# Splitting the expert mix of a GNN and MoE layer between VectorE and TensorE

## The chip, the cores and the metric

One core of a Trainium2 chip runs the whole program. The metric is the device time of one execution in microseconds (us); the figure for a kernel is the median of its runs.

## What is computed

A graph with 12,500 nodes of width 256 passes through a two-layer GCN with batch norm, and then through four experts (dense feed-forward layers) whose outputs are mixed by gates. The gates come from a graph attention: per node a normalised sum over its edges, a layer norm, the two best of four scores, and a softmax over those two. The last stage computes the gates from the attention sums and mixes:

```python
scores = _layernorm(agg, ln_gamma, ln_beta).reshape(M, HEADS, NUM_EXPERTS).mean(1)
topk_s, topk_i = jax.lax.top_k(scores, TOP_K)        # 2 of 4
w = jax.nn.softmax(topk_s, axis=-1)
for ei in range(NUM_EXPERTS):
    g = jnp.where(topk_i == ei, w, 0.0).sum(-1)
    hh = jax.nn.gelu(x @ W1[ei] + b1[ei], approximate=False)
    out = out + g[..., None] * (hh @ W2[ei] + b2[ei])
# and around it: x = x + out
```

All of it is float32.

## The kernel before

The nodes lie in 98 blocks of 128, one node to a partition. An earlier stage (attend) has written the four experts' outputs of all nodes to memory (made, 1,024 floats per node) and the attention sums to a table (places); an all-engine barrier lies between it and the last stage (combine). In combine, GpSimd gathers each block's row of sums by one indirect DMA (tiled), SyncE loads pairs of blocks of made and of x2 into 16 slots (y, res), VectorE computes the gates and then adds the four gated experts to res in place, two instructions per expert and pair, and ScalarE takes the root and the exponential for the gates and issues the store of each finished pair. The gates are made in two parts of 49 blocks: gather all of a part, compute its gates, mix its pairs, then the next part. A slot is loaded again when its store has landed, so the mix sets when loads start. ps is the program's whole PSUM, 8 banks, which combine doesn't use.

Of the kernel before, what the change touches and what calls it, by code (L numbers as in the profile page):

```python
# [19 lines left out]
ACT = mybir.ActivationFunctionType  # L20
AX = mybir.AxisListType

P = 128
N = 12500
D = 256
NW = (N + P - 1) // P
# [6 lines left out]
NE = 4  # L33
# [1760 lines left out]
CHUNKS = SC // CW  # L1794
DEEP = 3
XT = 2
GATE_SPLIT = NW // 2


def begins_at(k):  # L1800
# [378 lines left out]


HELD = 16


def combine(nc, c, places, place, b_gat, ln_gamma, ln_beta, x2, made, out):


    parts = ((0, GATE_SPLIT), (GATE_SPLIT, NW))
    most = max(b - a for a, b in parts)
    pairs_of = NW // XT
    with ExitStack() as ctx:  # L2190
        def sb(name, shape, dt=F32):
            return ctx.enter_context(nc.sbuf_tensor("g_" + name, shape, dt))
# [15 lines left out]
        gap_all = sb("gap", [P, most, NE])  # L2208
        y = sb("y", [P, HELD, XT, NE, D])
        res = sb("res", [P, HELD, XT, D])  # L2210
        s_w, s_dve, s_ask, s_root, s_e, s_x, s_use, s_done = (sem(x) for x in ("w", "dve", "ask", "root", "e", "x", "use", "done"))
        s_tiled = [sem("tiled0"), sem("tiled1")]
        s_in = [sem(f"in{k}") for k in range(HELD)]
        s_out = [sem(f"out{k}") for k in range(HELD)]
        with nc.Block() as block:
            @block.gpsimd
            def _(pool):
                for n, (lo, hi) in enumerate(parts):
                    for w in range(lo, hi):
                        nc.gpsimd.indirect_dma_start(  # L2220
                            out=tiled[:, w, :], out_offset=None, in_=places,
                            in_offset=bass.IndirectOffsetOnAxis(ap=place[:, w:w + 1], axis=0)).then_inc(s_tiled[n], 16)

            @block.sync
            def _(sp):
                for n, v in enumerate((b_gat, ln_gamma, ln_beta)):
                    sp.dma_start(vecs[:, n, :], v.rearrange("(a h) -> a h", a=1).to_broadcast([P, HG])).then_inc(s_w, 16)
                for k in range(pairs_of):
# [4 lines left out]
                                 made[k * XT * P:(k + 1) * XT * P, :].rearrange("(t p) d -> p t d", p=P)).then_inc(s_in[s], 16)  # L2233
                    sp.dma_start(res[:, s, :, :], node_rows(x2, k * XT, XT)).then_inc(s_in[s], 16)

            @block.scalar
            def _(act):
                def store(k):
                    s = k % HELD
                    act.wait_ge(s_done, k + 1)  # L2240
                    if k < pairs_of - 1:
                        act.dma_start(node_rows(out, k * XT, XT), res[:, s, :, :]).then_inc(s_out[s], 16)
                    else:
                        act.dma_start(out[k * XT * P:(NW - 1) * P, :], res[:, s, 0, :]).then_inc(s_out[s], 16)
                        act.dma_start(out[(NW - 1) * P:N, :], res[0:LASTROWS, s, 1, :]).then_inc(s_out[s], 16)
                k = 0
                for n, (lo, hi) in enumerate(parts):
                    act.wait_ge(s_ask, n + 1)
                    nc.scalar.activation(root_all[:, 0:hi - lo], two_all[:, 0:hi - lo], ACT.Sqrt).then_inc(s_root, 1)
                    act.wait_ge(s_e, n + 1)  # L2250
                    nc.scalar.activation(gates[:, lo:hi, :], gap_all[:, 0:hi - lo, :], ACT.Exp).then_inc(s_x, 1)
                    while (k + 1) * XT <= hi:
                        store(k)
                        k += 1
                for s in range(HELD):
                    uses = (pairs_of - s + HELD - 1) // HELD
                    act.wait_ge(s_out[s], 16 * uses + (16 if s == (pairs_of - 1) % HELD else 0))

            @block.vector
            def _(dve):  # L2260
                me = Steps(dve, s_dve)
                v = nc.vector

                def gates_of(n, lo, hi):

                    W = hi - lo
                    den, agg, sq, one, two = den_all[:, 0:W, :], agg_all[:, 0:W, :], sq_all[:, 0:W, :], one_all[:, 0:W], two_all[:, 0:W]
                    root, inv, score, rank, gap = (root_all[:, 0:W], inv_all[:, 0:W], score_all[:, 0:W, :], rank_all[:, 0:W, :],
                                                   gap_all[:, 0:W, :])
                    sums, gate = tiled[:, lo:hi, :], gates[:, lo:hi, :]  # L2270

                    def spread(x, m):
                        return x[:, :, None].to_broadcast([P, W, m])

                    def vec(m):
                        return vecs[:, m:m + 1, :].to_broadcast([P, W, HG])
                    dve.wait_ge(s_tiled[n], 16 * W)
                    me.link(v.tensor_scalar(den, sums[:, :, 0:HEADS], 1e-16, None, ALU.add))
                    me.link(v.reciprocal(den, den))  # L2279
                    me.link(v.tensor_tensor(agg.rearrange("p w (h e) -> p w h e", e=NE),  # L2280
                                            sums[:, :, HEADS:HEADS + HG].rearrange("p w (h e) -> p w h e", e=NE),
                                            den[:, :, :, None].to_broadcast([P, W, HEADS, NE]), ALU.mult))
                    dve.wait_ge(s_w, 48)
                    me.link(v.tensor_tensor(agg, agg, vec(0), ALU.add))  # L2284

                    me.link(v.tensor_reduce(one, agg, AX.X, ALU.add))
                    me.link(v.tensor_scalar(one, one, 1.0 / HG, None, ALU.mult))
                    me.link(v.tensor_tensor(agg, agg, spread(one, HG), ALU.subtract))  # L2288
                    me.link(v.tensor_tensor(sq, agg, agg, ALU.mult))  # L2289
                    me.link(v.tensor_reduce(two, sq, AX.X, ALU.add))  # L2290
                    me.link(v.tensor_scalar(two, two, 1.0 / HG, EPS, ALU.mult, ALU.add))
                    inverse_root(nc, dve, me, two, root, inv, s_ask, s_root, n + 1)
                    me.link(v.tensor_tensor(agg, agg, spread(two, HG), ALU.mult))  # L2293
                    me.link(v.tensor_tensor(agg, agg, vec(1), ALU.mult))  # L2294
                    me.link(v.tensor_tensor(agg, agg, vec(2), ALU.add))  # L2295

                    me.link(v.tensor_reduce(score, agg.rearrange("p w (h e) -> p w e h", e=NE), AX.X, ALU.add))  # L2297
                    me.link(v.tensor_scalar(score, score, 1.0 / HEADS, None, ALU.mult))

                    for e in range(NE):  # L2300
                        others = [j for j in range(NE) if j != e]
                        for m, j in enumerate(others):
                            op = ALU.is_ge if j < e else ALU.is_gt
                            to = rank[:, :, e] if m == 0 else one
                            me.link(v.tensor_tensor(to, score[:, :, j], score[:, :, e], op))  # L2305
                            if m:
                                me.link(v.tensor_tensor(rank[:, :, e], rank[:, :, e], one, ALU.add))  # L2307
                    me.link(v.tensor_reduce(two, score, AX.X, ALU.max))
                    me.link(v.tensor_tensor(gap, score, spread(two, NE), ALU.subtract))
                    dve.sem_inc(s_e)  # L2310
                    dve.wait_ge(s_x, n + 1)
                    me.link(v.tensor_scalar(rank, rank, 1.5, None, ALU.is_lt))
                    me.link(v.tensor_tensor(gate, gate, rank, ALU.mult))
                    me.link(v.tensor_reduce(one, gate, AX.X, ALU.add))
                    me.link(v.reciprocal(one, one))
                    me.link(v.tensor_tensor(gate, gate, spread(one, NE), ALU.mult))

                def mix(k):

                    s = k % HELD  # L2320
                    dve.wait_ge(s_in[s], 32 * (k // HELD + 1))
                    for e in range(NE):
                        if e:
                            dve.wait_ge(s_use, k * NE + e)
                        for t in range(XT):
                            w = k * XT + t
                            m = v.scalar_tensor_tensor(res[:, s, t, :], y[:, s, t, e, :], gates[:, w, e:e + 1], res[:, s, t, :],  # L2327
                                                       ALU.mult, ALU.add)
                        m.then_inc(s_use, 1)
                    dve.wait_ge(s_use, (k + 1) * NE)  # L2330
                    dve.sem_inc(s_done)
                k = 0
                for n, (lo, hi) in enumerate(parts):
                    gates_of(n, lo, hi)
                    while (k + 1) * XT <= hi:
                        mix(k)
                        k += 1


def gnn_ffn(nc, x, src, dst, gW1, gb1, gW2, gb2, ggamma, gbeta, wgat, att_src, att_dst, b_gat, ln_gamma, ln_beta,  # L2340
# [15 lines left out]
    with ExitStack() as ctx:  # L2356
# [42 lines left out]
        place = sb("place", [P, NW], U32)  # L2399
        attend(nc, c, ps, rows3, ffn_idx, same, ends, hist, places, place, xn, fW1, fb1, fW2, fb2, made)  # L2400
        c["sems"].give_back()
        combine(nc, c, places, place, b_gat, ln_gamma, ln_beta, x2, made, out)


# [20 lines left out]
```

## Time and profile before

| what | value |
|---|---|
| time, median of 3 runs (lowest to highest) | 6437.08 us (6425.11 to 6441.11) |
| the profiled execution: its own time / its span | 6419.6 us / 6417.6 us |
| busy in the whole span: TensorE / VectorE / ScalarE / GpSimd | 64% / 53% / 9% / 67% |
| the last stage: first gather to the end of the span | 6119.7 to 6417.6 us |
| the last stage: wait of VectorE for its first gathers | 75.2 us |
| the last stage: the slots' loads, waiting for stores | 160.9 us |

The span is what the profiler recorded of one execution. Busy shares are averages over stages with different limits; for the last stage, its own rows count. TensorE has no instruction in it before the change.

### The profile page before, as it was taken

What the parts mean: (1) busy time and instruction counts of PE and PEld (TensorE: products, weight loads), DVE (VectorE), ACT (ScalarE), POOL (GpSimd) and SP (SyncE); (2) the same over time, 40 slices, a digit from 0 to 9 for tenths busy, and PEclk for the clock granted to TensorE, in tenths of its full rate; (3) what the DMA queues carried; (4) which work ended last, traced back from release to release, by engine and by line L of the source; (5) the groups of instructions that cost most, each with busy time, mean ns of one, the idle gap of its engine ahead of it and who ended that gap; (6) DMA issues with size and microseconds to landing.
All of it is one profiled execution on the core that took longest, in us unless ns stands there. A gap on an engine that the chain in (4) does not pass through costs nothing. (4 is left out here: it accounts for less than half of the span.)

```text
span 6417.6 us, 69082 instructions
## 1 busy us (share of the span) xinstructions
PE 4114.6 (64%) x15903; PEld 3190.1 (50%) x15904; DVE 3390.1 (53%) x6770; ACT 567.8 (9%) x1348; POOL 4330.1 (67%) x4488
## 2 busy tenths in 40 slices
PE   0355555555665585556565666667789999999700
PEld 0134444444444464444444444445778888888600
DVE  4666555566655565566566666666712222222249
ACT  2000000000000010000000000001522222222200
POOL 6577777777777716777777777772077777777660
PEclk9977778888777897787778877888599999999855
DMA  3333333333333333333333333333622222222266
GB/s 112 118 109 103 103 104 105 103 104 103 104 112 104 105 93 105 105 105 105 105 105 105 105 105 105 105 105 85 201 77 67 67 59 67 75 64 61 62 244 252
DMA packets 361483, 677.19 MB, mean 106 GB/s; under 512 B 93645, under 2 KB 230612, under 8 KB 359873
## 3 DMA queue, kind: packets, MB, share of 16 engines
q0 software_dynamic: 193216, 430.42, 24.0%
q1 hardware_dynamic: 152298, 214.48, 9.9%
q10 hardware_dynamic: 15798, 30.41, 1.2%
q8 instruction: 60, 0.98, 0.1%
q14 instruction: 111, 0.90, 0.0%
HBM read 543.84 MB, written 132.75 MB: 105 GB/s over the span
## 5 line engine op out<-in xcount | busy, mean ns | idle before, releaser
L951 POOL DMA_INDIRECT v_got<-rows,gnn_idx x1568 | 1482.4, 945 | 629.0 <-issue 477.3
L951 POOL DMA_INDIRECT u_got<-rows,gnn_idx x1568 | 1514.3, 966 | 477.5 <-issue 477.5
L1366 PE MATMUL ps<-u_got,u_hot 128*128 x3328 | 1147.3, 506 | 834.0 <-issue 326.9
L1084 PE MATMUL ps<-v_got,v_hot 128*128 x3328 | 1135.8, 502 | 728.4 <-SPq L963 398.1
L1366 PEld LDWEIGHTS ps<-u_got,u_hot 128*128 128x128 f32 x3328 | 800.1, 252 | 1175.8 <-issue 1036.7
L1877 POOL DMA_INDIRECT a_got<-rows,ffn_idx x1122 | 1080.4, 963 | 341.9 <-issue 341.9
L1084 PEld LDWEIGHTS ps<-v_got,v_hot 128*128 128x128 f32 x3328 | 791.7, 249 | 998.1 <-issue 861.7
L1176 DVE TENSOR_TENSOR Z<-Z,ps 128x256 f32 x1664 | 698.5, 420 | 813.9 <-PE ps L1366 630.8
L1054 DVE TENSOR_TENSOR Z<-Z,ps 128x256 f32 x1664 | 698.8, 420 | 742.9 <-PE ps L1084 559.2
L1980 PE MATMUL ps<-a_xt,a_w 128*128 128x256 f32 x3136 | 703.4, 380 | 8.4 <-DMA a_b2r<-in_L_ffn_b 8.4
L1991 PE MATMUL ps<-a_w,a_hid 128*128 128x256 f32 x3136 | 700.8, 379 | 0.0
L2130 DVE TENSOR_TENSOR a_y<-ps,a_b2r 128x512 f32<-128x512 f32 x196 | 135.5, 691 | 1069.9 <-PE ps L1991 986.6
L1980 PEld LDWEIGHTS ps<-a_xt,a_w 128*128 128x128 f32 x3136 | 593.7, 191 | 87.9 <-DMA a_b2r<-in_L_ffn_b 8.8
L1991 PEld LDWEIGHTS ps<-a_w,a_hid 128*128 128x128 f32 x3136 | 595.8, 190 | 81.0
L1932 ACT ACTIVATE a_hid<-ps,a_b1c 128x256 f32<-128x256 f32 x784 | 327.4, 470 | 1026.3 <-PE ps L1980 1026.2
L1159 DVE TENSOR_TENSOR u_hot<-ps,gnn_lo 128x512 f32<-128x512 f32 x416 | 283.8, 683 | 3.1 <-ACT ps L1390 1.2
L1024 DVE TENSOR_TENSOR v_hot<-ps,gnn_lo 128x512 f32<-128x512 f32 x416 | 282.9, 680 | 3.4 <-ACT ps L1009 3.4
L1723 ACT ACTIVATE b_sq<-Z 128x512 f32<-128x512 f32 x49 | 30.5, 629 | 2035.9 <-DVE Z L1694 2023.7
L1868 POOL IOTA a_node_i<- 128x98 int32 x1 | 0.2, 211 | 271.0 <-POOLq L122 271.0
L2327 DVE SCALAR_TENSOR_TENSOR g_res<-g_y,g_gates,g_res 128x256 f32<-128x256 f32 x392 | 172.9, 482 | 12.2
L1039 DVE TENSOR_TENSOR v_hot_lo<-ps,dst_lo 128x640 bf16<-128x640 f32 x208 | 169.9, 817 | 0.0
L650 POOL DMA_INDIRECT d_near<-in_dst,d_row_i x98 | 117.2, 1196 | 59.4 <-DVEq L693 29.9
(396 smaller groups left out, 2463.0 us busy)
## 6 DMA issues: line engine op xcount, KB each, us to landing
made<-a_y SPq DMA_DIRECT2D x49, 1024.0 KB, 4.6
g_y<-made SPq DMA_DIRECT2D x49, 1024.0 KB, 8.4
u_got<-rows,gnn_idx POOLq DMA_INDIRECT x1568, 2.7
v_got<-rows,gnn_idx POOLq DMA_INDIRECT x1568, 2.7
a_got<-rows,ffn_idx POOLq DMA_INDIRECT x1122
places<-a_rows ACTq DMA_DIRECT2D x11, 1224.0 KB, 5.7
rows<-Z SPq DMA_DIRECT2D x7, 1792.0 KB, 12.2
rows<-Z SPq DMA_DIRECT2D x49, 256.0 KB, 2.2
```

The source lines that it names most:

```text
L951: nc.gpsimd.indirect_dma_start(out=got[:, g % SLOTS * QT + j, :], out_offset=None, in_=table, in_offset=bass.IndirectOffsetOnAxis(ap=idx[: ...
L1024: nc.vector.tensor_tensor(hot[:, s % 4, :, :], steps[:, None, :].to_broadcast([P, QT, P]), lo_f[:, bass.ds(k * QT, QT), None].to_broadcast ...
L1054: nc.vector.tensor_tensor(z, z, part[:, s % 2, j:j + 1, :], ALU.add).then_inc(s_add, 1)
L1084: m = nc.tensor.matmul(part[:, s % 2, j, :], hot[:, s % 4, j, :], got[:, bass.ds(slots[j], 1), :], start=True, stop=True)
L1159: v.tensor_tensor(hot[:, k % 4, :, :], steps[:, None, :].to_broadcast([P, QT, P]), lo_f[:, k * QT:(k + 1) * QT, None].to_broadcast([P, QT, ...
L1176: v.tensor_tensor(z, z, part[:, k % 2, j:j + 1, :], ALU.add).then_inc(s_add, 1)
L1366: m = nc.tensor.matmul(part[:, k % 2, j, :], hot[:, k % 4, j, :], got[:, bass.ds(slots[j], 1), :], start=True, stop=True)
L1877: nc.gpsimd.indirect_dma_start(out=got[:, k % DEEP, j, :], out_offset=None, in_=table, in_offset=bass.IndirectOffsetOnAxis(ap=idx[:, at:at ...
L1932: m = nc.scalar.activation(hid[:, e % 2, f, :, :], up[:, g, a, :, :], ACT.Gelu, bias=b1c[:, e, f:f + 1])
L1980: m = nc.tensor.matmul(up[:, g, a, :, :], w1[:, e, q, f * P:(f + 1) * P], xt[:, s, q, :, :], start=(q == 0), stop=(q == KC - 1))
L1991: m = nc.tensor.matmul(yp[:, e % 2, t, :], hid[:, e % 2, f, t, :], w2[:, e, f, :], start=(f == 0), stop=(f == FC - 1))
L2327: m = v.scalar_tensor_tensor(res[:, s, t, :], y[:, s, t, e, :], gates[:, w, e:e + 1], res[:, s, t, :], ALU.mult, ALU.add)
```

## The change

The gates are made in three parts, of 18, 36 and 44 blocks. Pairs with an even number are mixed by VectorE as before. For a pair with an odd number ScalarE writes eight 128x128 diagonal matrices (identity times the gate of each partition, two blocks times four experts, two sets of buffers), TensorE adds up in PSUM identity times res and the four products of a diagonal and an expert's output (five matmuls per block, 256 columns, float32), and ScalarE copies the PSUM bank back to res and issues the store. Four PSUM banks take turns. ScalarE writes the diagonals of the next odd pair before it drains the last one.

```diff
--- before.py
+++ after.py
@@ -1794,7 +1794,6 @@
 CHUNKS = SC // CW
 DEEP = 3
 XT = 2
-GATE_SPLIT = NW // 2
 
 
 def begins_at(k):
@@ -2179,14 +2178,18 @@
 
 
 HELD = 16
-
-
-def combine(nc, c, places, place, b_gat, ln_gamma, ln_beta, x2, made, out):
-
-
-    parts = ((0, GATE_SPLIT), (GATE_SPLIT, NW))
-    most = max(b - a for a, b in parts)
+PARTS = ((0, 18), (18, 54), (54, NW))
+BANKS = 4
+
+
+def combine(nc, c, ps, places, place, b_gat, ln_gamma, ln_beta, x2, made, out):
+
+
+    most = max(b - a for a, b in PARTS)
     pairs_of = NW // XT
+    part_of = [n for n, (lo, hi) in enumerate(PARTS) for k in range(lo // XT, hi // XT)]
+    by_pe = [k for k in range(pairs_of) if k % 2]
+    by_dve = [k for k in range(pairs_of) if not k % 2]
     with ExitStack() as ctx:
         def sb(name, shape, dt=F32):
             return ctx.enter_context(nc.sbuf_tensor("g_" + name, shape, dt))
@@ -2208,14 +2211,17 @@
         gap_all = sb("gap", [P, most, NE])
         y = sb("y", [P, HELD, XT, NE, D])
         res = sb("res", [P, HELD, XT, D])
+        diag = sb("diag", [P, 2, XT, NE, P])
+        mixed = ps[:, 0:BANKS, :].rearrange("p b (t d) -> p b t d", t=XT)
         s_w, s_dve, s_ask, s_root, s_e, s_x, s_use, s_done = (sem(x) for x in ("w", "dve", "ask", "root", "e", "x", "use", "done"))
-        s_tiled = [sem("tiled0"), sem("tiled1")]
+        s_gates, s_diag, s_mix, s_drain = (sem(x) for x in ("gates", "diag", "mix", "drain"))
+        s_tiled = [sem(f"tiled{n}") for n in range(len(PARTS))]
         s_in = [sem(f"in{k}") for k in range(HELD)]
         s_out = [sem(f"out{k}") for k in range(HELD)]
         with nc.Block() as block:
             @block.gpsimd
             def _(pool):
-                for n, (lo, hi) in enumerate(parts):
+                for n, (lo, hi) in enumerate(PARTS):
                     for w in range(lo, hi):
                         nc.gpsimd.indirect_dma_start(
                             out=tiled[:, w, :], out_offset=None, in_=places,
@@ -2233,25 +2239,69 @@
                                  made[k * XT * P:(k + 1) * XT * P, :].rearrange("(t p) d -> p t d", p=P)).then_inc(s_in[s], 16)
                     sp.dma_start(res[:, s, :, :], node_rows(x2, k * XT, XT)).then_inc(s_in[s], 16)
 
+            @block.tensor
+            def _(pe):
+                for i, k in enumerate(by_pe):
+                    s = k % HELD
+                    pe.wait_ge(s_in[s], 32 * (k // HELD + 1))
+                    if i >= BANKS:
+                        pe.wait_ge(s_drain, i - BANKS + 1)
+                    for t in range(XT):
+                        nc.tensor.matmul(mixed[:, i % BANKS, t, :], c["ident"][:, :], res[:, s, t, :], start=True, stop=False)
+                        if t == 0:
+                            pe.wait_ge(s_diag, i + 1)
+                        for e in range(NE):
+                            m = nc.tensor.matmul(mixed[:, i % BANKS, t, :], diag[:, i % 2, t, e, :], y[:, s, t, e, :],
+                                                 start=False, stop=(e == NE - 1))
+                    m.then_inc(s_mix, 1)
+
             @block.scalar
             def _(act):
                 def store(k):
                     s = k % HELD
-                    act.wait_ge(s_done, k + 1)
                     if k < pairs_of - 1:
                         act.dma_start(node_rows(out, k * XT, XT), res[:, s, :, :]).then_inc(s_out[s], 16)
                     else:
                         act.dma_start(out[k * XT * P:(NW - 1) * P, :], res[:, s, 0, :]).then_inc(s_out[s], 16)
                         act.dma_start(out[(NW - 1) * P:N, :], res[0:LASTROWS, s, 1, :]).then_inc(s_out[s], 16)
-                k = 0
-                for n, (lo, hi) in enumerate(parts):
+
+                def weights(i):
+
+                    k = by_pe[i]
+                    act.wait_ge(s_gates, part_of[k] + 1)
+                    if i >= 2:
+                        act.wait_ge(s_mix, i - 1)
+                    for t in range(XT):
+                        for e in range(NE):
+                            m = nc.scalar.activation(diag[:, i % 2, t, e, :], c["ident"][:, :], ACT.Copy,
+                                                     scale=gates[:, k * XT + t, e:e + 1])
+                    m.then_inc(s_diag, 1)
+
+                def drain(i):
+
+                    k = by_pe[i]
+                    act.wait_ge(s_mix, i + 1)
+                    nc.scalar.copy(res[:, k % HELD, :, :], mixed[:, i % BANKS, :, :]).then_inc(s_drain, 1)
+                    act.wait_ge(s_drain, i + 1)
+                    store(k)
+                left = []
+                for n, (lo, hi) in enumerate(PARTS):
                     act.wait_ge(s_ask, n + 1)
                     nc.scalar.activation(root_all[:, 0:hi - lo], two_all[:, 0:hi - lo], ACT.Sqrt).then_inc(s_root, 1)
                     act.wait_ge(s_e, n + 1)
                     nc.scalar.activation(gates[:, lo:hi, :], gap_all[:, 0:hi - lo, :], ACT.Exp).then_inc(s_x, 1)
-                    while (k + 1) * XT <= hi:
-                        store(k)
-                        k += 1
+                    for k in range(lo // XT, hi // XT):
+                        if k % 2:
+                            i = k // 2
+                            weights(i)
+                            left.append(i)
+                            if len(left) > 1:
+                                drain(left.pop(0))
+                        else:
+                            act.wait_ge(s_done, k // 2 + 1)
+                            store(k)
+                for i in left:
+                    drain(i)
                 for s in range(HELD):
                     uses = (pairs_of - s + HELD - 1) // HELD
                     act.wait_ge(s_out[s], 16 * uses + (16 if s == (pairs_of - 1) % HELD else 0))
@@ -2317,24 +2367,24 @@
 
                 def mix(k):
 
-                    s = k % HELD
+                    s, i = k % HELD, k // 2
                     dve.wait_ge(s_in[s], 32 * (k // HELD + 1))
                     for e in range(NE):
                         if e:
-                            dve.wait_ge(s_use, k * NE + e)
+                            dve.wait_ge(s_use, i * NE + e)
                         for t in range(XT):
                             w = k * XT + t
                             m = v.scalar_tensor_tensor(res[:, s, t, :], y[:, s, t, e, :], gates[:, w, e:e + 1], res[:, s, t, :],
                                                        ALU.mult, ALU.add)
                         m.then_inc(s_use, 1)
-                    dve.wait_ge(s_use, (k + 1) * NE)
+                    dve.wait_ge(s_use, (i + 1) * NE)
                     dve.sem_inc(s_done)
-                k = 0
-                for n, (lo, hi) in enumerate(parts):
+                for n, (lo, hi) in enumerate(PARTS):
                     gates_of(n, lo, hi)
-                    while (k + 1) * XT <= hi:
-                        mix(k)
-                        k += 1
+                    dve.sem_inc(s_gates)
+                    for k in by_dve:
+                        if part_of[k] == n:
+                            mix(k)
 
 
 def gnn_ffn(nc, x, src, dst, gW1, gb1, gW2, gb2, ggamma, gbeta, wgat, att_src, att_dst, b_gat, ln_gamma, ln_beta,
@@ -2399,7 +2449,7 @@
         place = sb("place", [P, NW], U32)
         attend(nc, c, ps, rows3, ffn_idx, same, ends, hist, places, place, xn, fW1, fb1, fW2, fb2, made)
         c["sems"].give_back()
-        combine(nc, c, places, place, b_gat, ln_gamma, ln_beta, x2, made, out)
+        combine(nc, c, ps, places, place, b_gat, ln_gamma, ln_beta, x2, made, out)
 
 
 # ---- launch: one core; inputs and outputs as the reference has them ----
```

## Rows read from the trace of the kernel before

**Rows 1.** VectorE in order of time, 6285 to 6330 us: start, length, instruction.

```profile
6284.86 11.81 DVE L2327 SCALAR_TENSOR_TENSOR g_res<-g_y,g_gates,g_res 128x256 f32<-128x256 f32 x25
6296.82 0.36 DVE L2278 TENSOR_SCALAR g_den<-g_tiled 128x196 f32<-128x196 f32 x1
...
6320.65 9.36 DVE L2327 SCALAR_TENSOR_TENSOR g_res<-g_y,g_gates,g_res 128x256 f32<-128x256 f32 x20
```

**Rows 2.** Groups, 6020 to 6420 us: count, busy us, mean ns, idle before, releaser.

```profile
L2220 POOL DMA_INDIRECT g_tiled<-places,place x98 | 95.3, 973 | 41.1 <-issue 29.6 <-PEq L2215 11.5
...
L1991 PE MATMUL ps<-a_w,a_hid 128*128 128x256 f32 x84 | 18.8, 379 | 0.0
...
L2006 PE MATMUL ps<-ident,a_tail 128*20 128x128 f32 x3 | 0.8, 409 | 46.9 <-DVEq L2153 46.9
L2251 ACT ACTIVATE g_gates<-g_gap 128x196 f32<-128x196 f32 x2 | 0.7, 366 | 23.2 <-DVEq L2310 23.2
```

**Rows 3.** Busy time by engine in one stretch: PE, PEld, DVE, ACT, POOL, clock, DMA.

```profile
6240.00:6297.00 57.00, 0.00 (x0) 0.00 (x0) 53.05 (x122) 0.00 (x0) 3.71 (x4) 0.50 1.05 405
```

## The prediction

> The change acts only on the last stage, 6119.7 to 6417.6 us of the span, which VectorE bounds once its first gathers are in: 49 pairs of eight instructions at 0.47 us, 3.8 us a pair, and two gate sets of 23.8 us each [rows 1]. Gathers come every 1.25 us (973 ns busy and the issue gap) [rows 2], so the first part's 49 land near 6182.
>
> After the change 18 gathers suffice: they land near 6145, and the smaller gate set, an estimate of 15 us, ends near 6160. Five VectorE pairs take 19 us; part two's gathers land near 6189, its gates end near 6209. From there ScalarE, not VectorE, should set the pace. For each odd pair it writes eight diagonals, each below the 0.37 us of a 128x196 activation [rows 2], together about 2.8, drains a bank (estimated 0.7), issues two stores (0.4 each, like the load issues) and waits on semaphores: about 5 us. TensorE needs ten matmuls, 3.8 us at the 379 ns of the high clock, but about 8.2 us at the low one, where 128 columns took 409 ns [rows 2]; the clock stands at 0.50 when the stage begins [rows 3], so each part starts slowly, some 5 us lost. Part two: nine odd pairs, 50 us, to 6259; its last gates then end near 6273. Part three: eleven odd pairs, 60 us, and 6 for the last drain and store: 6339 to 6345. DMA has about 76 MB to move; at 405 GB/s [rows 3] that is 190 us from 6120, so it stays just behind. The sum is about 73 us off the span.
>
> If TensorE stayed at the low clock throughout, 20 pairs at 8.2 us would end near 6393, time 6412. The strongest way to slower: diagonals, low-clock matmuls and drain not overlapping, about 12.5 us a pair, so that 20 of them end near 6479, time about 6498.
>
> I forecast 6364 us, 6336 to 6408; faster 0.94, same 0.03, slower 0.03.

## The result, and the profile after

The time fell from 6437.27 to 6360.76 us (medians of 4 runs each), a ratio of 0.988 (95% interval 0.9862 to 0.9899), 76.5 us less. The forecast was 6364.

| | before | after |
|---|---|---|
| span of the profiled execution | 6417.6 us | 6346.1 us |
| first gather of the last stage | 6119.7 us | 6126.6 us |
| length of the last stage | 297.9 us | 219.5 us |
| VectorE's waits for gathers | 75.2 us, once | 54.2 us, three waits |
| loads' wait for stores (SyncE's queue, within the stage) | 160.9 us | 44.3 us |

The stage lost 78.4 us. It began 6.8 us later than before, which is no work of the change: the code ahead of it is the same, and in the seven profiled executions of this study the stage began anywhere from 6119.7 to 6135.2 us. So below, a kernel's stage length (first gather to the end of the span) is compared, beside its timed median. A stage length is that of one execution, for the change the fastest of its four (6348.0 us, the others 6359.4 to 6362.7), so differences of 1 or 2 us between stages are not read as effects.

VectorE after the change, in order of time (start, length, instruction; in brackets the idle time before it and what ended it). These answer to [rows 1]:

```profile
6168.84 18.83 DVE L2377 SCALAR_TENSOR_TENSOR g_res<-g_y,g_gates,g_res 128x256 f32<-128x256 f32 x40 [0.17 <-DVE g_gates L2366]
6198.82 0.23 DVE L2328 TENSOR_SCALAR g_den<-g_tiled 128x144 f32<-128x144 f32 x1 [11.15 <-DMA g_tiled<-places,place]
...
6219.06 30.31 DVE L2377 SCALAR_TENSOR_TENSOR g_res<-g_y,g_gates,g_res 128x256 f32<-128x256 f32 x64
...
6279.13 22.52 DVE L2377 SCALAR_TENSOR_TENSOR g_res<-g_y,g_gates,g_res 128x256 f32<-128x256 f32 x48
6303.99 3.63 DVE L2377 SCALAR_TENSOR_TENSOR g_res<-g_y,g_gates,g_res 128x256 f32<-128x256 f32 x8 [2.35 <-DMA g_res<-x]
6313.57 3.63 DVE L2377 SCALAR_TENSOR_TENSOR g_res<-g_y,g_gates,g_res 128x256 f32<-128x256 f32 x8 [5.94 <-DMA g_res<-x]
...
6338.06 3.63 DVE L2377 SCALAR_TENSOR_TENSOR g_res<-g_y,g_gates,g_res 128x256 f32<-128x256 f32 x8 [4.03 <-DMA g_res<-x]
```

A pair costs VectorE 3.8 us as before, but mixing starts 42 us into the stage (6168.8 less 6126.6) and VectorE has 25 pairs instead of 49. Its last five pairs each wait for their load.

The groups of the stage (mean ns of one, idle time before, releaser), beside [rows 2]:

```profile
L2254 PE MATMUL ps<-g_y,g_diag 128*128 128x256 f32 x384 | 100.4, 408 | 83.6 <-ACT g_diag L2276 83.6
L2226 POOL DMA_INDIRECT g_tiled<-places,place x98 | 95.4, 974 | 41.1 <-issue 29.6 <-POOLq L122 11.5
...
L2276 ACT ACTIVATE g_diag<-ident,g_gates 128x128 f32<-128x128 f32 x192 | 58.7, 388 | 43.8 <-DVEq L2381 29.3 <-issue 10.8 <-DVEq L2384 3.8
...
L2284 ACT COPY g_res<-ps 128x512 f32<-128x512 f32 x24 | 13.9, 580 | 16.3 <-PE ps L2254 10.8 <-issue 5.4
```

24 odd pairs have 192 products of a diagonal and an expert, and the trace has 384 matmul records for them: one float32 matmul is two records. TensorE in order of time at the start of part two (one block is 8 records of products and 2 of identity):

```profile
6221.51 3.78 PE L2254 MATMUL ps<-g_y,g_diag 128*128 128x256 f32 x8 [25.61 <-ACT g_diag L2276]
6225.08 0.90 PE L2250 MATMUL ps<-g_res,ident 128*128 128x256 f32 x2
6225.82 1.89 PE L2254 MATMUL ps<-g_y,g_diag 128*128 128x256 f32 x8
6227.55 0.59 PE L2250 MATMUL ps<-g_res,ident 128*128 128x256 f32 x2
6227.98 1.89 PE L2254 MATMUL ps<-g_y,g_diag 128*128 128x256 f32 x8
6229.70 0.59 PE L2250 MATMUL ps<-g_res,ident 128*128 128x256 f32 x2
```

The first block's four products take 3.78 us, all later ones of this part 1.89. Warm (at the high clock), a block starts every 2.16 us (6229.70 less 6227.55), a pair every 4.32. By stretch (busy us of PE, PEld, DVE, ACT, POOL; granted clock, DMA share, GB/s), beside [rows 3]:

```profile
6200.00:6219.00 19.00, 0.00 (x0) 0.00 (x0) 16.63 (x46) 1.84 (x3) 14.70 (x15) 0.50 0.92 332
6219.00:6225.00 6.00, 3.50 (x8) 2.86 (x9) 5.61 (x13) 4.62 (x15) 4.57 (x5) 0.50 0.32 98
6225.00:6260.00 35.00, 35.00 (x162) 30.72 (x161) 29.46 (x64) 23.02 (x68) 20.38 (x21) 0.99 1.00 366
6260.00:6279.00 19.00, 2.67 (x13) 2.01 (x11) 16.73 (x44) 2.68 (x4) 0.00 (x0) 0.68 1.05 403
...
6300.00:6320.00 20.00, 19.10 (x89) 16.48 (x87) 8.66 (x20) 13.15 (x41) 0.00 (x0) 1.00 1.05 401
```

TensorE has no gap in part two. While the second gates are made (6198.8 to 6219.1) no pair is stored, so no slot comes free, and SyncE's queue waits for 18.3 us:

```profile
SPq L2238 <- DMA out<-g_res: 44.3, 6, 18.3
...
6203.70 2.32 SPq L2240 DMA_DIRECT2D g_res<-x  x1
6224.37 0.36 SPq L2238 DMA_DIRECT2D g_y<-made  x1
```

The first line is the queue's waits for stores (us in all, times, longest), the others are the last issue before that wait and the first behind it. From 6246 on the transfers run at 402 GB/s to 6320, also while the third gates are made, and the last load lands at 6338. The chain that ended last tells the same; from 6245 to 6324 it is SyncE's queue issuing loads, one behind the other:

```profile
6232.46 1.73 PE ps L2254 x8
6234.61 1.74 PE ps L2254 x8
6236.99 8.07 DMA out<-g_res
6245.49 1.32 SPq L2240
...
6318.89 3.88 SPq L2240
6322.81 1.22 SPq L2238
6324.08 13.96 DMA g_res<-x
6338.06 0.89 DVE g_res L2377 x2
```

### The profile page after: what moved, and what is told of

Same layout as the page of the kernel before. It is cut to its first block and busy times, and to the rows that moved or that the text cites. A ratio compares the mean times of both kernels' runs of the same rounds, so it can differ in the third digit from the quotient of the medians.

```text
span 6346.1 us, 70139 instructions
## 1 busy us (share of the span) xinstructions
PE 4242.2 (67%) x16383; PEld 3296.1 (52%) x16384; DVE 3314.0 (52%) x6625; ACT 642.9 (10%) x1568; POOL 4331.8 (68%) x4488
```

## The experiments

Two questions were open. Which part of the change gave the time, the split of the mix or the three gate parts? And what sets the end now, the transfers (as the chain says) or TensorE with ScalarE (as the forecast said)?

| kernel | median, before beside it | ratio (95%) | stage |
|---|---|---|---|
| three parts alone | 6404.12, 6429.05 | 0.9961 (0.9947 to 0.9975) | 272.7 |
| split alone, two parts | 6381.13, 6429.05 | 0.9925 (0.9908 to 0.9941) | 246.6 |
| whole change, 17.3 MB less to load | 6336.80, 6429.05 | 0.9858 (0.9841 to 0.9874) | 206.1 |
| whole change, half of the odd pairs' mix | 6352.47, 6429.05 | 0.9879 (0.9862 to 0.9895) | 218.4 |
| whole change, early drain | 6353.16, 6432.34 | 0.9873 (0.9856 to 0.9889) | 221.1 |

**Three parts alone**, on the kernel before (with a third semaphore for the gathers, not shown):

```diff
-    parts = ((0, GATE_SPLIT), (GATE_SPLIT, NW))
+    parts = ((0, 18), (18, 54), (54, NW))
```

> Three gate parts alone; VectorE still mixes all 49 pairs. The stage (first gather to the end of the span) took 297.9 us before and 219.5 after the change. Theory (the split of the mix gives most): gates one start 27 us into the stage, 15 us long, then 9 pairs, gates 20, 18 pairs, gates 22, 22 pairs at 3.78 us each: 270 to 275 us, time about 6412. Rival (the early start by smaller gate parts gives most): 245 us or less, time below 6385.

Measured: 272.7 us, 25.2 less than before. VectorE in order of time, the starts of its gates and of its mixing:

```profile
6154.37 0.30 DVE L2278 TENSOR_SCALAR g_den<-g_tiled 128x72 f32<-128x72 f32 x1 [39.77 <-DMA g_tiled<-places,place]
...
6169.59 34.05 DVE L2327 SCALAR_TENSOR_TENSOR g_res<-g_y,g_gates,g_res 128x256 f32<-128x256 f32 x72
6203.79 0.23 DVE L2278 TENSOR_SCALAR g_den<-g_tiled 128x144 f32<-128x144 f32 x1
...
6292.42 0.25 DVE L2278 TENSOR_SCALAR g_den<-g_tiled 128x176 f32<-128x176 f32 x1
...
6314.66 82.93 DVE L2327 SCALAR_TENSOR_TENSOR g_res<-g_y,g_gates,g_res 128x256 f32<-128x256 f32 x176
```

It waits 39.8 us for its gathers instead of 75.2, 35 less, and pays 57.6 us for three sets of gates (15.2 + 20.1 + 22.2) instead of 47.8 for two, 9.8 more. That makes 25.6 us, beside 25.2 measured. It never waits for a load. The early start does not give most.

**The split alone**, the changed kernel with the old parts:

```diff
-PARTS = ((0, 18), (18, 54), (54, NW))
+PARTS = ((0, NW // 2), (NW // 2, NW))
```

> TensorE and ScalarE mix the odd pairs, but the gates are made in the two old parts of 49 blocks. Theory (the split of the mix gives most): first gates end 86 us into the stage, 12 odd pairs at 4.32 us and 7 for the cold start to 145, gates to 169, then 57 us and a tail of 5: 226 to 236 us, time about 6370. Rival (the early start gives most): 255 us or more, time above 6395.

Measured: 246.6 us, 51.3 less than before, between the two ranges. The split is the larger part, but the expectation left the transfers out: all 16 slots are loaded early, and then the queues have next to nothing to do until the first stores, in this stretch 23 GB/s:

```profile
6205.00:6224.00 19.00, 0.00 (x0) 0.00 (x0) 17.02 (x45) 2.46 (x9) 14.73 (x15) 0.50 0.12 23
```

The load of pair 16 was issued 92.7 us into the stage (54.0 with the whole change), that of pair 48 at 223.3 (196.2). The last is 27.1 us later, and so is the end (246.6 less 219.5). VectorE waited 38.4 us for loads.

**17.3 MB less to load**: from pair 16 on only two of the four experts' outputs are loaded, and all work of the engines is kept; these pairs mix two stale experts:

```diff
+                    m = NE if k < HELD else NE // 2
-                    sp.dma_start(y[:, s, :, :, :].rearrange("p t e d -> p t (e d)"),
-                                 made[k * XT * P:(k + 1) * XT * P, :]...
+                    sp.dma_start(y[:, s, :, 0:m, :].rearrange("p t e d -> p t (e d)"),
+                                 made[k * XT * P:(k + 1) * XT * P, 0:m * D]...
```

> The changed kernel, but from pair 16 on only two of the four experts' outputs are loaded (the other two in the slot are left from an earlier pair): 17.3 MB less, all engine work kept. Theory (transfers set the end now): the stage falls from 219.5 to 208 to 212 us, where TensorE's 11 odd pairs of part three end; VectorE's waits for loads, 21.9 us, vanish. Rival (TensorE and ScalarE set the end, and waits for loads are only slack): 218 to 221 us.

Measured: 206.1 us, 13.4 less, just under the range of the theory. VectorE's last part now runs through, in one line:

```profile
6278.89 41.38 DVE L2378 SCALAR_TENSOR_TENSOR g_res<-g_y,g_gates,g_res 128x256 f32<-128x256 f32 x88
```

Its list of waits has no load any more, and the stage ends with TensorE's eleven pairs, which have no gap between their first block and their last:

```profile
6281.33 3.78 PE L2255 MATMUL ps<-g_y,g_diag 128*128 128x256 f32 x8 [16.53 <-ACT g_diag L2277]
...
6329.05 1.89 PE L2255 MATMUL ps<-g_y,g_diag 128*128 128x256 f32 x8
```

The last part took 55.3 us (6278.9 to 6334.2) instead of 67.0 (6279.1 to 6346.1), 11.7 of the 13.4 us. In timed medians this kernel was 92.3 us faster than the kernel before beside it, the change 76.5.

**Half of the odd pairs' mix**: TensorE and ScalarE leave out experts 2 and 3 there; loads and VectorE's work as in the change.

```diff
-                        for e in range(NE):
+                        for e in range(NE // 2):
                             m = nc.tensor.matmul(...
...
-                        for e in range(NE):
+                        for e in range(NE // 2):
                             m = nc.scalar.activation(diag[...
```

> The changed kernel, but odd pairs are mixed from two of the four experts: four diagonals and six matmuls instead of eight and ten, all loads and VectorE's work kept. Theory (transfers set the end now): 213 to 220 us for the stage, at most a few us off 219.5 by earlier stores. Rival (TensorE and ScalarE set the end): eleven odd pairs of part three 1.7 us shorter each, 198 to 203 us, where VectorE's eleven pairs end.

Measured: 218.4 us, 1.1 less, in the range of the theory (213 to 220). With 40% of TensorE's matmuls and half of the diagonals gone the end stayed, and VectorE's last pairs wait for loads as before:

```profile
6287.22 22.52 DVE L2377 SCALAR_TENSOR_TENSOR g_res<-g_y,g_gates,g_res 128x256 f32<-128x256 f32 x48
6312.83 3.63 DVE L2377 SCALAR_TENSOR_TENSOR g_res<-g_y,g_gates,g_res 128x256 f32<-128x256 f32 x8 [3.10 <-DMA g_res<-x]
6322.10 3.63 DVE L2377 SCALAR_TENSOR_TENSOR g_res<-g_y,g_gates,g_res 128x256 f32<-128x256 f32 x8 [5.64 <-DMA g_res<-x]
...
6345.48 3.63 DVE L2377 SCALAR_TENSOR_TENSOR g_res<-g_y,g_gates,g_res 128x256 f32<-128x256 f32 x8 [4.07 <-DMA g_res<-x]
```

**Early drain**: the last odd pair of a part is drained before the next gates.

```diff
-                for i in left:
-                    drain(i)
+                    while left:
+                        drain(left.pop(0))
```

> The changed kernel, but ScalarE drains and stores the last odd pair of each part before the next part's gates and not after them; same work, same bytes. After the change the loads from pair 23 on stood behind pair 7's store, 18 us, in which the queues ran dry. Theory (transfers set the end, so what fills that hole comes off the end): two more pairs of loads, 2.6 MB, about 6 us at 400 GB/s, fit into the hole: 211 to 215 us for the stage instead of 219.5. Rival (the hole is slack, only the pace of the last part counts): 218 us or more, since the last gates start some 2 us later.

Measured: 221.1 us; the theory's 211 to 215 missed, and the rival's 218 or more held. In timed medians it was 79.2 us faster than the kernel before beside it, the change 76.5, with intervals that overlap. The two loads did move into the hole (pair 23's from 97.8 us into the stage to 79.9), but a new hole opened behind them. The stretches from 72.5 to 91.5 us into the stage, now filled, and from 91.5 to 103.5, where the new hole begins:

```profile
6205.00:6224.00 19.00, 0.00 (x0) 0.00 (x0) 16.48 (x43) 1.84 (x3) 14.60 (x15) 0.52 1.05 384
6224.00:6236.00 12.00, 7.79 (x25) 6.52 (x26) 11.14 (x27) 5.48 (x17) 9.08 (x10) 0.63 0.63 218
```

With 16 slots no more than 25 pairs can be loaded while only 9 are mixed, however soon those are stored (16 more than are stored). Pair 30's load was issued 120.5 us into the stage (120.3 in the change), the last at 195.4 (196.2). So in both kernels the stretch in which transfers set the pace begins at about 120 us. That its start is set by when the second gates let slots go fits these times, but no run moved the second of the three gate parts alone.

## Why the prediction was right, and which of its steps were not

The time was right: 6364 us was forecast, 6360.76 measured, and the time fell clear of the noise, as forecast. The main cause of the 76.5 us is that VectorE, which bounded the last stage, mixes 25 pairs of blocks instead of 49, while TensorE and ScalarE do the others beside it; the smaller first gate part is the second cause. The runs show both. The stage, from its first gather to the end, was 297.9 us long before and 219.5 after. With the split alone and the two old gate parts it took 246.6, so the split is worth 51.3 us; with three parts alone and VectorE mixing everything it took 272.7, so the parts are worth 25.2. Together they make 76.5, against 78.4 measured for the whole change. In timed medians the two were 47.9 and 24.9 us faster than the kernel before beside them.

- **VectorE bounds the last stage before the change: right.** It was busy for 53.05 of 57 us in the mix, with TensorE empty, and a pair cost it 3.8 us before and after.
- **The early start: right, a few us late.** The forecast had the first gates ready 40 us into the stage and the second at 89; they came at 42 and 92.5. The last gather of part two took 5.0 us from its start to land, where the forecast left about 1.5 (54 gathers at 1.25 us are 67.5, and it had them landed at 69). That the loads' traffic slowed it is likely but was not tested: before the change, with the first loads all but done, the last gather of part one took 2.35.
- **ScalarE sets the pace at 5 us an odd pair: wrong.** TensorE did in part two (the pairs of the second gates), at 4.32 us: it had no gap from 6225 to 6260. ScalarE's own work was 2.45 us for eight diagonals (2.8 forecast; a single one is 388 ns, not below the 0.37 us that the forecast read, but they overlap), 0.58 for the drain (0.7 forecast) and 0.9 to 1.2 for two store issues (0.8), so about 4 us, and it waited some 0.2 us for TensorE in most pairs.
- **The ten matmuls of a pair take 3.8 us warm: mis-sized, they took 4.32.** The forecast took the 379 ns of a record as a matmul's price. Records overlap, and a float32 matmul has two of them: 0.432 us for 256 columns (2.16 us for five). The row that the forecast read says so: 84 records in 18.8 us, 0.224 each.
- **A cold start costs 5 us a part: too much.** The granted clock was 0.50 (1.2 GHz) while TensorE was empty, and the first four products took 3.78 us instead of 1.89, 0.94 a matmul (0.82 assumed). But it did not last: the first two blocks of the three parts took 6.5 to 7.3 us instead of 4.32, so 2 to 3 us were lost in each.
- **Transfers stay just behind the engines: wrong, the step that mattered.** The forecast divided 76 MB by 405 GB/s, 190 us, as if the queues never paused. They do: a slot, the buffer of one pair, can be loaded again only when its store has landed, so loads run 16 pairs ahead at most. While the second gates were made no pair was stored, the loads' queue waited 18.3 us for a slot, and the rate fell to 98 GB/s at the end of that wait. From about 120 us into the stage the transfers ran at 402 GB/s and set the end. With 17.3 MB of the later loads left out and all engine work kept, the stage fell from 219.5 to 206.1 us, and VectorE's 21.9 us of waits for loads vanished. With half of TensorE's and ScalarE's mixing left out and all bytes kept, it stayed at 218.4.

So the cause was forecast rightly, but that the end came out within a few us is luck: two errors cancelled. The forecast allowed the last part, from its gates to the end, 66 us for eleven odd pairs at a pace that was too slow. The engines alone needed 55.3 (measured with the 17.3 MB left out), and the transfers stretched that to 67.0.

The idle time of the queues could not be handed back by order alone. When the last odd pair of each part was drained and stored before the next gates, its successor's load started 18 us sooner, but the next load then waited instead, and the stage was 221.1 us long. The number of slots limits how far loads run ahead. That this limit decides the end, together with the time of the second gates, fits these runs but is not shown: more slots, or three gate parts of other sizes, were not tried.

## What to carry to other kernels

When one engine's work is split over two, compute the whole stage's bytes over the measured rate from the moment the queues can run without a pause, not from the start of the stage; the buffers in flight and the longest stretch in which none is freed give that moment. A chain of waits that turns from an engine's instructions to a DMA queue's issues says that the bound has moved, and a run with fewer bytes beside a run with less work separates the two. Before pricing a matmul from its record, divide a stretch of back-to-back records by their number and count how many make up one matmul.

## What the runs showed of the hardware

- Loads and stores together moved 402 GB/s over 74 us on this one core after the change and 405 over 57 us before it; loads with the small gathers alone moved 376 to 378 over 15 and 30 us. The Trainium skill, "DMA: Bandwidth & Descriptors", section "Where 436 GB/s comes from", says that for transfers between HBM and SBUF a limit of about 358 GB/s per core binds, half of what a stack gives to two cores. A single running core was not held to it here; the measured rate decides.
- Eight activations of 128 columns with a per-partition scale took 2.45 us, although the record of one is 388 ns long: records overlap here too, by 93 ns (2.45 less 0.388 is 295 ns for each of the seven others). The Trainium skill, "ScalarE: Activation LUTs", section "What ACT_TABLE_LOAD costs", gives 280 ns and 0.833 ns an element for an activation with one such operand, which is 387 ns for 128, and an overlap of 93 ns back to back; the trace agrees with both.
- TensorE's clock fell again late in the stage. At 6329 us, after waits of 1.16, 2.66 and 1.45 us for loads and diagonals with a few us of work between them, the granted clock was 0.50 and four products took 3.78 us instead of 1.89.
